# Low parts of the last quads on VectorE, and the head of layer two in another order

### What is the reference?

```python
def _L0_conv_ref(x, cfc, theta_w, theta_b, phi_w, phi_b, g_w, g_b, out_w, out_b):
    ...
    s = xf * gate
    theta = jnp.einsum('oc,ncl->nol', theta_w, s) + theta_b[None, :, None]
    phi = jnp.einsum('oc,ncl->nol', phi_w, s) + phi_b[None, :, None]
    g = jnp.einsum('oc,ncl->nol', g_w, s) + g_b[None, :, None]
    attn = jax.nn.softmax(jnp.einsum('nci,ncj->nij', theta, phi), axis=-1)
    nl = jnp.einsum('ncj,nij->nci', g, attn)
    nl = jnp.einsum('oc,ncl->nol', out_w, nl) + out_b[None, :, None]
    out = s + nl
...
def _L1_conv_ref(x, w_qkv, w_out, b_out, g):
    ...
    q = jax.nn.softmax(q, axis=2) * scale
    k = jax.nn.softmax(k, axis=3)
    v = v / n
    context = jnp.einsum('bhdn,bhen->bhde', k, v)
    out = jnp.einsum('bhde,bhdn->bhen', context, q)
    ...
    return (y - mean) * jax.lax.rsqrt(var + EPS) * g[None, :, None, None]
...
x = x + _L0_conv_ref(_gn(x), ...)
x = x + _L1_conv_ref(_gn(x), ...)
```

### What does the change do?

GpSimd subtracts the low parts of the first 116 quads only; VectorE those of the last twelve, in its own order, each at the step of its high part, and the low part of the last block's attention output. ScalarE splits layer two's weights before, not after, the high part of the last block's output. The filler matmuls that TensorE runs after the last output are 7, not 16. In layer two VectorE takes the first chunk's key maxima before and between the norm of the second chunk, and centres the output weights (`wo`) in the second chunk.

```diff
@@ -102,6 +102,7 @@
     STORE_AT, FETCH_AT = 39, 43
     TURN_AT = 8
     KEPT = 6
+    DVE_LOW_FROM = CELLS - 12
     STAGED = 5
     AGAIN = NCK - 2 - STAGED
 
@@ -194,6 +195,7 @@
         self.cell_sent = [sem(f"cell_sent{r}") for r in range(self.RING)]
         self.ph_ready = sem("ph_ready")
         self.pl_ready = sem("pl_ready")
+        self.pl_late = sem("pl_late")
         self.ph_used = sem("ph_used")
         self.pv_done = sem("pv_done")
         self.sums = sem("sums")
@@ -216,6 +218,12 @@
             return self.pT[:, 0:self.SLOTS:self.SLOTS - 1, :, at, :]
         slot = 2 * u % self.SLOTS
         return self.pT[:, slot:slot + 2, :, at, :].rearrange("p t a ... -> p (t a) ...")
+
+    def low_done(self, m):
+
+        if m < self.DVE_LOW_FROM:
+            return self.pl_ready, m + 1
+        return self.pl_late, m - self.DVE_LOW_FROM + 1
 
     def cell(self, n):
         return self.cells[:, n % self.RING, :]
@@ -367,12 +375,11 @@
                 ins = pool.tensor_tensor(p, p.bitcast(F32), high.bitcast(F32), ALU.subtract)
             ins.then_inc(self.pl_ready, 1)
 
-        for m in range(CELLS):
+        for m in range(self.DVE_LOW_FROM):
             prob_low(m)
             b, at = divmod(m - (self.NL_AT - self.LEAD), BLOCK)
             if at == 0 and 0 <= b < NCK - 1:
                 out_low(b)
-        out_low(NCK - 1)
 
 
     def pe(self, pe):
@@ -454,7 +461,7 @@
 
         def weigh_low(m):
             u, j = divmod(m, UNIT_QUADS)
-            pe.wait_ge(self.pl_ready, m + 1)
+            pe.wait_ge(*self.low_done(m))
             for i in range(QUAD):
                 kt = j * QUAD + i
                 ins = pe.matmul(psO[:, u % 2, 0:UNIT], self.gT_h[:, kt, :], self.turned(u, kt),
@@ -528,10 +535,10 @@
             if at == 0 and 0 <= b < NCK - 1:
                 output(b)
         output(NCK - 1)
-        keep_clock(pe, psO[:, 0, 0:P], sh.grp[:], sh.ident[:], 16)
-
-
-    def act(self, act):
+        keep_clock(pe, psO[:, 0, 0:P], sh.grp[:], sh.ident[:], 7)
+
+
+    def act(self, act, weights_high):
         sh = self.sh
 
         def exp(n):
@@ -576,7 +583,7 @@
                     act.wait_ge(*self.sent(n))
             if m >= 2:
                 act.wait_ge(self.ph_used, m - 1)
-                act.wait_ge(self.pl_ready, m - 1)
+                act.wait_ge(*self.low_done(m - 2))
             at = slice(j * QUAD, (j + 1) * QUAD)
             if self.over_end(u):
                 for t in range(2):
@@ -653,6 +660,7 @@
             if at == 0 and 0 <= b < NCK - 1:
                 residual_part(b)
         residual_part(NCK - 1)
+        weights_high()
         out_high(NCK - 1)
 
 
@@ -791,6 +799,18 @@
             else:
                 ins = tt(self.rb[:, u % 2, :], psO[:, u % 2, 0:UNIT], self.rb[:, u % 2, :], ALU.mult)
             ins.then_inc(self.weighed, 1)
+
+        def prob_low(m):
+            u, j = divmod(m, UNIT_QUADS)
+            dve.wait_ge(self.ph_ready, m + 1)
+            p = self.turned(u, slice(j * QUAD, (j + 1) * QUAD))
+            high = self.ph[:, m % 2, :, :].rearrange("p k (a q) -> p a k q", q=QB)
+            tt(p, p.bitcast(F32), high.bitcast(F32), ALU.subtract).then_inc(self.pl_late, 1)
+
+        def last_out_low():
+            dve.wait_ge(self.nlh_ready, NCK)
+            dve.wait_ge(self.nll_ready, NCK - 1)
+            tt(self.nl_l[:], self.rb[:], self.nl_h[:].bitcast(F32), ALU.subtract).then_inc(self.nll_ready, 1)
 
         def residual(b, k):
             if k == 0:
@@ -836,7 +856,10 @@
                     residual(b, at)
                 if at == KT:
                     x1_stats(b)
+            if self.DVE_LOW_FROM <= s - self.HIGH_LAG < CELLS:
+                prob_low(s - self.HIGH_LAG)
         weigh(UNITS - 1)
+        last_out_low()
         for k in range(KT):
             residual(NCK - 1, k)
         x1_stats(NCK - 1)
@@ -1187,13 +1210,17 @@
         var(n - 1)
 
 
-    def act(self, act):
-        sh, ps = self.sh, self.ps
+    def weights_high(self, act):
+
         act.wait_ge(self.w_loaded, 32)
         for k in range(KT):
             act.activation(self.wh[:, k, 0:C], self.wf[:, k, 0:C], ACT.Copy)
             act.activation(self.wh[:, k, C:2 * C], self.wf[:, k, 2 * C:3 * C], ACT.Copy)
             act.activation(self.wh[:, k, 2 * C:3 * C], self.wf[:, k, C:2 * C], ACT.Copy).then_inc(self.wh_ready, 1)
+
+
+    def act(self, act):
+        sh, ps = self.sh, self.ps
 
         def t_high(i):
             act.wait_ge(self.t_normed, i + 2)
@@ -1446,24 +1473,31 @@
 
         norm_columns()
         t_first()
-        t_norm(1)
-        dve.wait_ge(self.bc_ready, 1)
-        ts_(self.bc[:], sh.pr[:, C_BOUT:C_BOUT + KT], self.bsum[:], None, ALU.subtract).then_inc(self.bc_ready, 1)
-
-        dve.wait_ge(self.w_loaded, 32)
-        dve.tensor_reduce(self.wsum[:, 0, :], self.wo[:], AX.X, ALU.add).then_inc(self.wo_step, 1)
-        dve.wait_ge(self.wo_step, 1)
-        ts_(self.wsum[:, 1, :], self.wsum[:, 0, :], -1.0 / C, None, ALU.mult).then_inc(self.wo_step, 1)
-        dve.wait_ge(self.wo_step, 2)
-        for k in range(KT):
-            ins = ts_(self.wo[:, k, :], self.wo[:, k, :], self.wsum[:, 1, k:k + 1], None, ALU.add)
-        ins.then_inc(self.wo_step, 1)
+
+        def centre_wo():
+
+            dve.wait_ge(self.w_loaded, 32)
+            dve.tensor_reduce(self.wsum[:, 0, :], self.wo[:], AX.X, ALU.add).then_inc(self.wo_step, 1)
+            dve.wait_ge(self.wo_step, 1)
+            ts_(self.wsum[:, 1, :], self.wsum[:, 0, :], -1.0 / C, None, ALU.mult).then_inc(self.wo_step, 1)
+            dve.wait_ge(self.wo_step, 2)
+            for k in range(KT):
+                ins = ts_(self.wo[:, k, :], self.wo[:, k, :], self.wsum[:, 1, k:k + 1], None, ALU.add)
+            ins.then_inc(self.wo_step, 1)
 
         for i in range(NCK):
             if 0 < i <= self.NOQ:
                 t_norm(i + 1)
             k_max(i, 0)
+            if i == 0:
+                t_norm(1)
             k_max(i, 1)
+            if i == 0:
+                dve.wait_ge(self.bc_ready, 1)
+                ts_(self.bc[:], sh.pr[:, C_BOUT:C_BOUT + KT], self.bsum[:], None,
+                    ALU.subtract).then_inc(self.bc_ready, 1)
+            if i == 1:
+                centre_wo()
             if i > self.NOQ:
                 q_low(i - 1, 0)
             if self.NOQ < i < self.LAST:
@@ -1538,7 +1572,7 @@
 
         @block.scalar
         def _(act):
-            first.act(act)
+            first.act(act, lambda: second.weights_high(act))
             second.act(act)
 
         @block.vector
```

### What does the profiler show before the change?

One profiled execution on the slowest core, in us unless ns is written; L12 is line 12 of the kernel. 1 busy time (PEld: TensorE's weight loads), 2 busy tenths in 40 slices (PEclk: granted clock), 3 DMA queues, 4 the chain that ended last, 5 costly groups with the idle time before them and its releaser, 6 DMA issues.

```text
span 607.9 us, 9410 instructions; the slowest of 8 cores (601.8 to 607.9 us)
## 1 busy us (share of the span) xinstructions
PE 550.9 (91%) x3320; PEld 485.0 (80%) x3320; DVE 465.0 (76%) x744; ACT 396.8 (65%) x615; POOL 372.4 (61%) x206
## 2 busy tenths in 40 slices
PE   0498976889999999999999999999988899999994
PEld 0487855678998998998998989999976778988973
DVE  4833479968989988988998988998982156577668
ACT  4233455757887787787788787788785435556554
POOL 6800000667898887897887888889799943323210
PEclk9999998989999999999999999999998979999998
DMA  8200356899987888898898899888797700000003
GB/s 229 82 2 4 135 173 155 192 191 209 198 199 184 227 212 207 217 220 195 216 215 198 215 207 219 224 210 194 181 224 163 236 1 1 1 2 2 0 1 138
DMA packets 36207, 92.39 MB, mean 152 GB/s; under 512 B 9152, under 2 KB 10816, under 8 KB 36160
## 3 DMA queue, kind: packets, MB, share of 16 engines
q1 hardware_dynamic: 36160, 91.79, 62.5%
HBM read 16.26 MB, written 8.39 MB: 41 GB/s over the span
## 4 chain that ended last, share of the span: by engine, by line
PE 74%; DVE 8%; SPq 5%; POOL 4%; DMA 3%; ACT 2%; issue 2%; DVEq 0%; ACTq 0%
PE psA L383 9%; PE psA L387 9%; PE psA L384 9%; PE psO L449 8%; PE psO L460 8%; PE psO L451 8%; PE l_ps L1057 5%; POOL pT L367 4%; PE l_ps L1047 3%; SPq L275 3%; PE l_ps L1100 2%; PE psM L387 2%; DVE cells L765 2%; PE psM L383 2%; DMA pT<-cells 2%
## 5 line engine op out<-in xcount | busy, mean ns | idle before, releaser
L367 POOL TENSOR_TENSOR pT<-pT,ph 128x1024 fp32r<-128x1024 f32 x104 | 249.3, 2411 | 126.4 <-ACT ph L586 126.4
L755 DVE TENSOR_SCALAR_CACHE_REDUCE cells<-psA 128x1024 f32<-128x1024 f32 x128 | 154.0, 1203 | 28.2 <-PE psA L387 18.4
L765 DVE STREAM_TRANSPOSE cells<-cells 128x1024 f32<-128x1024 f32 x128 | 158.1, 1235 | 4.4 <-ACT cells L542 4.3
L586 ACT ACTIVATE ph<-pT 128x1024 fp32r<-128x1024 f32 x104 | 110.2, 1060 | 71.3 <-PE psO L451 50.9
L542 ACT ACTIVATE cells<-cells,nm 128x1024 f32<-128x1024 f32 x128 | 145.6, 1138 | 8.5 <-DVE nm L760 8.5
L449 PE MATMUL psO<-ph,gT_h 128*128 128x256 f32 x512 | 129.0, 285 | 3.6 <-ACT ph L586 3.6
L451 PE MATMUL psO<-ph,gT_l 128*128 128x256 f32 x512 | 127.9, 282 | 0.0
L383 PE MATMUL psA<-phi_h,th 128*128 128x512 f32 x256 | 103.6, 405 | 12.8 <-DVE cells L755 11.3
L449 PEld LDWEIGHTS psO<-ph,gT_h 128*128 128x128 f32 x512 | 97.3, 190 | 10.2 <-ACT ph L586 5.5
L387 PE MATMUL psA<-phi_l,th 128*128 128x512 f32 x256 | 102.3, 400 | 0.0
L451 PEld LDWEIGHTS psO<-ph,gT_l 128*128 128x128 f32 x512 | 97.2, 190 | 5.2
(11 more groups left out here) (191 smaller groups left out, 819.8 us busy)
## 6 DMA issues: line engine op xcount, KB each, us to landing
pT<-cells SPq DMA_DIRECT2D x512, 128.0 KB, 3.1
cells<-in_x SPq DMA_DIRECT2D x8, 512.0 KB, 10.7
xr<-in_x SPq DMA_DIRECT2D x8, 512.0 KB, 5.4
th_d<-th_out SPq DMA_DIRECT2D x6, 512.0 KB, 2.6
th<-th_d SPq DMA_DIRECT2D x6, 512.0 KB, 5.7
x_d<-xr SPq DMA_DIRECT2D x6, 512.0 KB, 3.3
l_xs<-x_d SPq DMA_DIRECT2D x6, 512.0 KB, 9.2
out_y<-l_xs SPq DMA_DIRECT2D x3, 512.0 KB, 2.9
```

Of the source, the lines that this page charges most:

```text
L367: ins = pool.tensor_tensor(p, p.bitcast(F32), high.bitcast(F32), ALU.subtract)
L586: ins = act.activation(self.ph[:, m % 2, :, :].rearrange("p k (a q) -> p a k q", q=QB), self.turned(u, at).bitcast(F32), ACT.Copy)
L755: ts_(self.cell(n), self.score_tile(n), 1.0, None, ALU.mult, ALU.max, accum_out=self.mx[:, r % 2, c:c + 1]).then_inc(self.evaced, 1)
L765: dve.transpose(self.cell(n), self.cell(n)).then_inc(self.flipped, 1)
```

### How fast was the old version?

| what | us |
|---|---|
| median of 3 runs (lowest, highest) | 607.56 (606.75, 608.71) |
| profiled execution, slowest core's span | 609.67, 607.9 |
| last evacuation of a score tile (VectorE), start | 443.49 |
| last flip of a cell (VectorE), start | 453.85 |
| last low part of a quad (GpSimd), end | about 485.35 |
| last product of a quad (TensorE), end | 486.15 |
| eight product matmuls with the high part of a quad and four with its low part, when nothing waits | one quad every 1.43 |
| sums of layer two's norm ready for TensorE (VectorE), end | about 493.8 |
| statistics of a block (VectorE), two instructions | 1.29 |
| first k maximum of layer two (VectorE), start | 504.69 |
| GpSimd, first low part of layer two's second chunk, start and length | 502.22, 2.40 |
| granted TensorE clock, mean over the span, all cores | 0.975 to 0.986 |

### Faster or slower?

Run time stayed within half a per cent, down by 0.28%.

The kernel with the change takes 606.54 us (median of 20 runs, 605.53 to 607.7), the kernel before 608.29 us (median of 20 runs). The ratio is 0.9972, with a 95% interval of 0.9964 to 0.9981: a gain of 0.28%, or 1.2 to 2.2 us. It is clear of noise, and a quarter of the 6.7 us forecast. In some executions of every kernel the cores of one die show a lower clock and the time is 2% or so longer: the medians count them, the ratios leave them out.

The account below looks back on a forecast made before the run. GpSimd's low parts were taken to pace the last six quads. Drain 3.0, last low part 0.3, fillers 1.9 and first chunk 1.5 sum to 6.7 us: 607.56 becomes 600.8 us, 597.6 to 603.8 in 8 of 10 cases.

Parts of the forecast that it names:

- The drain: Last quads of attention: with VectorE doing six low parts, the block's work ends about 482.3 instead of 485.35 us, 3.0 us saved.
- quads 116 to 119: First of the twelve quads moved to VectorE: they bring nothing, as the last unit's first high part waits until 464.51 us.
- VectorE's first low part: Drain of the attention: it stands ahead of the last flip and is likely to wait for GpSimd; no separate size.
- last low part: Last block's attention output: its low part goes from 1.29 us to about 1.0 us on VectorE, 0.3 us saved.
- Fillers: TensorE after the last output: fillers end at 495.86 us, sums are ready at 493.8; seven end before them, 1.9 us saved.
- the 2.2 us forecast: After the last output: the fillers' 1.9 us and the last low part's 0.3 us taken together.
- First chunk of layer two: First key maximum no longer behind 2.82 us of centring: 2.5 us sooner, 1.5 us left as next keys wait for GpSimd.
- The centring: Layer two's output weights on VectorE: 2.82 us of work ahead of the first key maximum, fitting idle time in the second chunk.

### Why was the prediction wrong?

**The main cause.** The forecast was 6.7 us, with 3.0 of them from a faster drain of the last quads; measured were 1.2 to 2.2 us. The drain of the attention did become faster, and the gain never got past ScalarE. The change moves the split of layer two's weights, six activations, ahead of the high part of the last block's output. ScalarE works its queue in order, and the split waits for the DMA of the weights. In the mean of eight cores the last weighting of the attention output (VectorE's L800, whose result the high part is made of) started 4.2 us earlier than before, and the high part that reads it only 0.1 us earlier; on the slowest core ScalarE began the split at 484.31 us, released by that DMA, and the high part at 486.17 us, 5.7 us after its data was ready. Two runs show it from both sides. With all low parts given back to GpSimd and the rest of the change kept, the drain ended 4.1 us later and the kernel took the same: 606.14 us, ratio to the kernel before 0.9968 (0.9947 to 0.9989) against 0.9972. With the high part put back ahead of the weights and VectorE's low parts kept, it started 3.6 us earlier, and the kernel took 605.33 us, ratio 0.9942 (0.9918 to 0.9965); with sixteen fillers as well, behind which the clock stays up, 602.44 us, ratio 0.9918 (0.9888 to 0.9947), 3.3 us below the changed kernel.

**The drain, 3.0 us forecast.** The mechanism was right: GpSimd did set the pace of the last six quads, quads 116 to 119 brought nothing, since the last unit's cells land as late as before (in the mean its first high part started 20.2 us after the first high part of quad 112, against 20.4 before), and VectorE's first low part did wait for GpSimd. It was even undersized: a low part of 1024 columns takes 1.23 us on VectorE, not 1.3 to 1.35, and the last weighting moved by 4.2 us. The step that failed is the next one, that 3 us earlier at the last low part are 3 us saved: 4.2 us at the last weighting became 0.1 us at the output's high part. The prediction looked at GpSimd, VectorE and TensorE there, and took the weights' move on ScalarE as a detail of the last low part's 0.3 us. Whether the weights had landed was not asked. Before, the split stood behind the high part and began at 487.17 us without a wait, so no row showed the landing; it could be bounded only by the DMA's issue, 472.7 and 473.5 us, and its 10.5 and 11.7 us to landing, which give 483 to 485 us. The six pieces take 1.9 us more. That sum alone gives a high part at about 486 us, as before.

The change also moved the transfer of the weights: SyncE issues it only behind the residual of the block before, which now stands between VectorE's low parts (4.4 us of waiting on the slowest core), so the weights' transfer is issued 3.4 us later than before, 31.0 instead of 27.6 us after the first high part of quad 112. That cost nothing: with all low parts on GpSimd it was issued at 27.7 us again, and ScalarE still began the split no sooner, at 40.7 us against 40.1 in the changed kernel. The time to landing is no constant: on the slowest cores it was 10.5 and 11.7 us before and 8.5 and 9.6 us after, with the later issue.

**Fillers, 1.9 us forecast, and last low part, 0.3 us.** Together they gave 1.54 us in the mean of eight cores, from the output's high part to the root of layer two (ScalarE's first instruction for the inverse root of its norm). The last low part is done 0.65 us sooner after the high part (1.34 instead of 1.99 us), more than the 0.3 us forecast: VectorE took 0.69 us where GpSimd had taken 1.29, and of the two it was GpSimd, busy with the weights beside it, that did the waiting (4.68 us for its six pieces on the slowest core, against 4.16 us before, where GpSimd did the last low part itself). That leaves 0.9 us for the fillers, and the changed kernel with sixteen of them again is 0.92 us slower on this stretch. The term was sized by the slowest core before, where sixteen fillers took 5.31 us, much of it at half clock (0.52 granted from 490 to 494 us), and the stretch 10.02 us; on the other seven they took 4.00 to 4.96 us. For the slowest core alone the 2.2 us forecast came true: 7.86 us in the changed kernel.

**First chunk of layer two, 1.5 us forecast.** From the root to the end the cores take 0.88 us less in the mean, with little spread (110.3 to 111.0, before 111.2 to 111.7). The next chunk's first key product does wait for GpSimd's low part, as forecast, for 0.7 us. But the norm of that chunk now stands behind the first key maximum, so GpSimd's low part itself starts 1.2 us later after the root than before (6.7 against 5.6 us on the slowest cores), and part of the gain is paid for with that. The centring in the second chunk cost nothing: it ended 0.6 us ahead of what VectorE waits for next. Its 2.82 us before, which the forecast took for its length, were mostly a wait too: they ended with GpSimd's low part (502.22 to 504.62 us), and in the second chunk, with GpSimd idle, the same two instructions take 0.62 us.

**The clock.** It was not forecast to take part, and in the changed kernel it does not lengthen what follows the root. The late high part leaves TensorE idle for 6.8 us on the slowest core; the output's products then run at half clock (0.50 granted from 488 to 490 us), the seven fillers last 2.3 to 2.9 us, partly at half clock, and the wait behind them is 0.5 to 1.1 us. When the high part comes early, with seven fillers, these run at full clock in 1.72 us on seven of eight cores, and the wait behind them grows to about 3 us; on seven cores the granted clock falls to half, and 1.9 us of the 3.6 us are lost again, 1.7 of them in the six further fillers directly ahead of the keys. The Trainium skill, page "TensorE: Matmul & The Clock Gate", Part 1, has it that "the default state is throttled, and activity releases the throttle"; the traces agree, with 5.33 us at 0.50 and 2.84 us at 1.00 for these same six. The number of fillers and the order on ScalarE belong together: by the traces 7 fit the late high part, and 16 the early one. In the timed runs seven and sixteen are not told apart in either order.

**What stays open.** The traces' means give 2.5 us for the change, the timed runs 1.2 to 2.2 us. The traces hold one execution each, and the runs go by the slowest core; no run here takes that apart. With the high part early and sixteen fillers, the twelve low parts were not taken away from VectorE, so their worth there, about 3.3 us by the high part's start, was not timed; with seven fillers it was, and came to 0.9 us (0.9942 against 0.9957, the intervals overlap). Not run either: the weights' transfers in another place of SyncE's queue, ahead of the six loads of layer two's input, after which they now come.

### What carries over to other kernels?

When an instruction is moved ahead in an engine's queue, ask what it waits for and who stands behind it; an idle slot counts for nothing if the moved work's data lands after it. A wait hidden behind other work leaves no row: work out the landing of a DMA from its issue and its time to landing before putting anything that needs it on the path, and take it as rough, as here the time to landing fell by 2 us when the issue came later. Fillers that keep a clock are cut to the wait that they bridge, so when that wait or the clock ahead of it changes, they must be cut anew.

### What did the runs show of the hardware?

- The same subtraction of 128x1024 fp32 in SBUF takes 2.36 to 2.42 us on GpSimd and 1.23 us on VectorE.
- Such subtractions on the two engines wait for one another. VectorE's first low part started at 454.50 us and took 2.70 us: GpSimd was subtracting until 456.11, and 1.1 us later VectorE was done. The Trainium skill, page "SBUF — State Buffer", section "Who interferes with whom", says that a VectorE instruction with two SBUF inputs contends with a GpSimd instruction that reads SBUF; the traces agree. Small instructions suffer as well. With the high part early, GpSimd's split of the weights fell beside the norm's sums, and two one-column instructions of VectorE (L1362) took 1.44 us on core 4 where they take 0.34 us in the changed kernel. The wait goes the other way too: GpSimd's six pieces of the split take 4.68 us with VectorE's 0.69 us low part beside them, and 4.16 us without.
- With the high part early and seven fillers, the fall of the granted clock differs from core to core in one execution: a wait of 2.69 us left it at 1.00 on core 0, behind waits of 2.85 to 3.31 us on cores 1 to 6 it fell to half (the six fillers ahead of the keys took 4.14 to 5.37 us), and on core 7 it fell behind a wait of 1.68 us (they took 4.52 us). With all low parts on GpSimd and the high part ahead of the weights it fell on one core behind a wait of 1.39 us (4.42 us).
